# A channel loop that loads three channels ahead, in front of its gate wait

### Which function is being tuned?

```python
# x: (4, 96, 256, 256) float32; DIM = 96, HID = 192, C2 = 384, P = 8
x = einsum('oc,bchw->bohw', w_in, groupnorm(x))        # 96 -> 384 channels
xf = rfft2(8x8 patches of x) * fft_filt                # a filter for each frequency
x = irfft2(xf)
x1, x2 = split(dwconv3x3(x, w_dw))                     # 192 + 192 channels
x = gelu(relu(dwconv3x3(x1, w_dw3))) * relu(dwconv5x5(x2, w_dw5))
out = x_in + einsum('oc,bchw->bohw', w_out, x)         # 192 -> 96 channels
```

### What does the change do?

SP's order in the channel loop of the convolution stage. Three loads of d, not two, are issued ahead of the loop. In the pass for channel t SP issues the load of channel t+3, not t+2, in front of the store of channel t-1; in the first pass of a chunk that load comes behind the store and the basis loads instead. The load's own waits (y_low and border copies of channel t, whose buffer it takes) are written as before, and the ring still has three buffers. No other engine's program is touched.

```diff
-            for t in range(D_RING - 1):
+            for t in range(D_RING):
                 load(t)
             for n in range(B_RING, PIECES):
                 load_basis(n)
             for t in range(HID):
-                if t + D_RING - 1 < HID:
-                    load(t + D_RING - 1)
+                if t % CHUNK and t + D_RING < HID:
+                    load(t + D_RING)
                 if t:
                     store(t - 1)
-                if t and t % CHUNK == 0:
-                    for k in range(PIECES):
+                if t % CHUNK == 0:
+                    for k in range(PIECES if t else 0):
                         load_basis(t // CHUNK * PIECES + k)
+                    load(t + D_RING)
             store(HID - 1)
```

### What does the profiler show before the change?

One profiled execution on the slowest core, in us unless ns is written; L12 is line 12 of the kernel. 1 busy time (PEld: TensorE's weight loads), 2 busy tenths in 40 slices (PEclk: granted clock), 3 DMA queues, 4 the chain that ended last, 5 costly groups with the idle time before them and its releaser, 6 DMA issues. The chain is left out here.

```text
span 1538.0 us, 25929 instructions; the slowest of 8 cores (1525.5 to 1538.0 us)
## 1 busy us (share of the span) xinstructions
PE 1153.3 (75%) x7744; PEld 1040.3 (68%) x7744; DVE 628.9 (41%) x826; ACT 565.6 (37%) x778; POOL 355.1 (23%) x1094
## 2 busy tenths in 40 slices
PE   3877999698777776777776977777777777758877
PEld 3767999598766776777776977676777767712222
DVE  3676776333434444443332344434333433312222
ACT  2554666332333333333332333333333333333333
POOL 1100000002333333333330033333333333300000
PEclk8997999899888888888888998888888888888898
DMA  9965999955555555555555645555565556589998
GB/s 240 272 173 176 335 336 331 290 166 144 146 146 145 147 144 147 148 148 154 144 152 157 177 117 147 147 146 147 143 147 148 146 148 154 137 244 307 290 298 241
DMA packets 130198, 289.42 MB, mean 188 GB/s; under 512 B 26709, under 2 KB 51882, under 8 KB 130048
## 3 DMA queue, kind: packets, MB, share of 16 engines
q1 hardware_dynamic: 122896, 262.79, 62.7%
q0 software_dynamic: 3360, 11.80, 3.0%
q10 hardware_dynamic: 3808, 13.17, 2.3%
HBM read 194.70 MB, written 93.00 MB: 187 GB/s over the span
## 5 line engine op out<-in xcount | busy, mean ns | idle before, releaser
L520 PE MATMUL psC<-y_high,mat_high 128*128 128x256 f32 x1152 | 383.4, 333 | 251.4 <-DVE mat_low L605 237.8
L601 DVE TENSOR_TENSOR y_low<-d,y_high 128x1024 fp32r<-128x1024 f32 x192 | 236.7, 1233 | 535.4 <-ACT y_high L563 459.3
L520 PEld LDWEIGHTS psC<-y_high,mat_high 128*128 128x128 f32 x1152 | 259.3, 225 | 259.6 <-issue 259.5
L563 ACT CAST y_high<-d 128x1024 fp32r<-128x1024 f32 x192 | 201.0, 1047 | 583.4 <-DMA d<-y_d 558.3
L520 PE MATMUL psC<-y_high,mat_low 128*128 128x256 f32 x1152 | 363.6, 316 | 0.0
L520 PE MATMUL psC<-y_low,mat_high 128*128 128x256 f32 x1152 | 363.3, 315 | 0.0
L520 PEld LDWEIGHTS psC<-y_high,mat_low 128*128 128x128 f32 x1152 | 260.4, 226 | 0.0
L520 PEld LDWEIGHTS psC<-y_low,mat_high 128*128 128x128 f32 x1152 | 258.7, 225 | 0.0
L714 PE MATMUL psD<-g,w_out 96*96 96x512 f32 x268 | 142.5, 688 | 45.6 <-ACT g L695 39.2
L648 POOL COPY shared<-d 128x64 f32<-128x64 f32 x192 | 55.1, 287 | 496.9 <-DMA d<-y_d 455.4
L508 PE MATMUL psC<-feat,shared 112*128 112x192 f32 x768 | 130.1, 333 | 26.0 <-DMA shared<-in_basis 25.9
(11 more groups left out here) (89 smaller groups left out, 1421.0 us busy)
## 6 DMA issues: line engine op xcount, KB each, us to landing
d<-y_d SPq DMA_DIRECT2D x384, 271.8 KB, 4.3
y_d<-y SPq DMA_DIRECT2D x64, 544.0 KB, 5.7
g<-g_d SPq DMA_DIRECT2D x33, 768.0 KB, 20.0
shared<-in_basis SPq DMA_DIRECT2D x96, 224.0 KB, 2.8
g_d<-shared SPq DMA_DIRECT2D x192, 104.0 KB
y_d<-y SPq DMA_DIRECT2D x64, 272.0 KB, 5.0
xp<-in_x_patches SPq DMA_DIRECT2D x17, 768.0 KB, 12.2
xr<-in_x_tiles SPq DMA_DIRECT2D x33, 384.0 KB, 17.0
```

The source lines that it names most:

```text
L520: pe.matmul(out[:, j * NT:(j + NJ - 1) * NT], mat[mk][:, t // 2 % 2, start:start + 128], parts[yk][:, q % 2 * (NJ - 1) * NT:(q % 2 + 1) * ...
L563: act.copy(split(y_high, t % H_RING), own_patches(t)).then_inc(high_set, 1)
L601: v.tensor_tensor(split(y_low, t % L_RING), own_patches(t), split(y_high, t % H_RING).bitcast(F32), ALU.subtract).then_inc(low_set, 1)
```

### How fast was the old version?

| What | Value |
|---|---|
| Time, median of 3 runs | 1534.47 us (1533.28 to 1535.53) |
| Profiled execution, its own time | 1539.52 us |
| Its span, slowest core | 1538.0 us (cores 1525.5 to 1538.0 us) |
| TensorE matmul busy | 1153.3 us, 75% |
| VectorE busy | 628.9 us, 41% |
| ScalarE busy | 565.6 us, 37% |
| GpSimd busy | 355.1 us, 23% |
| First and last load of d | 297.0 and 1335.0 us |
| Load of d, issue to landing | 3.3 / 4.3 / 7.5 us (least, median, most) |

### Did it help?

The edit saved 17.6% of the run time.

The changed kernel takes 1263.84 us (median of 4 runs, 1260.3 to 1266.94) against 1533.88 us (4 runs, 1533.18 to 1535.53) of the kernel before: a ratio of 0.8238, 95% interval 0.8214 to 0.8261, or 270 us less. The profiled execution took 1264.78 us, with a span of 1263.2 us.

The account below looks back on a forecast made before the run. A ring of waits, 9.46 us per two channels, was taken as the bound; passing three, with later landings, gives 7.1 us a pair. Saving 2.36 us x 96, less 2 us, is 225 us: 1309 us, range 1255 to 1375 us.

Parts of the forecast that it names:

- a ring and not an engine set the pace: In the channel loop, waits from gate t-2 through store, load, cast and y_low to gate t take 9.46 us per two channels.
- the same ring would pass three channels: In the channel loop, the load after gate t-2 becomes that of t+3, giving 9.46 x 2/3 = 6.3 us a pair.
- loads would land 1 us later as the DMA share rose above 0.8: Loads of d in the channel loop: landings about 1 us later, as the DMA share rises above 0.8.
- The forecast pair of 7.1 us: Time for two channels of the loop after the change, 2.36 us less than 9.46 us, over 96 pairs.
- The lower end of the range, 1255 us: Whole kernel time if a pair of channels in the loop takes 6.5 us.
- The upper end, 1375 us: Whole kernel time if loads of d land 2 us later still.
- several floors near 6 us would keep it off 6.3 us: In the channel loop, three floors near 6 us a pair, among them TensorE 6.0 and DMA 5.7, not all met.
- The way to a slower kernel: SP's load waits hold back stores, gelu's buffers and gate if GpSimd lags; 0.2 us a pair more makes 1553 us; chance 0.02.

### Why was the prediction right, and what it sized wrongly?

The main cause: SP issued each load of d behind the gate of an earlier channel, and so gate, store issue, load, landing, cast, y_low and the next gate made a ring of waits. Before the change one lap of 9.46 us passed two channels; after it a lap of 9.72 us passes three. A pair of channels fell from 9.45 to 6.48 us, 2.97 us; over 96 pairs that would be 285 us, the loop from its first y_low to its last shrank by 272.5 us, and the time fell by 270 us.

**That a ring and not an engine set the pace: right.** In 440 us of the loop before the change SP's queue waited 236.3 us, for gates alone. With one of TensorE's three passes left out of the kernel before, a pair stayed at 9.45 us and the time at 1536.27 us beside 1543.47 us. With a wait that lengthened the way from gate to load by 2.1 us, a pair grew by 1.74 us and the time by 153 us.

**That the same ring would pass three channels: right.** The cast done twice in the changed kernel, 1.05 us more in each lap, lengthened a pair by 0.59 us; at two channels a lap it would be about 1 us, and if the ring had not bound, about none. With the third load issued ahead of the loop and every load in the loop left behind the store, as before, the kernel took 1544.15 us beside 1543.47 us of the kernel before: how many loads are started at the outset does not count, their place in SP's order does.

**That loads would land 1 us later as the DMA share rose above 0.8: wrong in size.** The share did rise, from 0.59 to 0.86, but a load, from its issue to the landing of both its transfers, went from 5.13 to 5.31 us in the mean, and a whole lap grew by about 0.3 us (9.72 us for 9.46 us). The forecast pair of 7.1 us was 6.48 us; that 0.6 us over 96 pairs is 60 us, some more than the gap between the forecast 1309 us and the measured 1263.84 us. Two thirds of the old lap, 6.3 us, with a small addition would have been the better sum. The lower end of the range, 1255 us, stood for pairs of 6.5 us and was so nearly the right one. The upper end, 1375 us, was said to stand for landings 2 us later still; by the prediction's own reckoning two thirds of 2 us over 96 pairs would add 128 us to 1309 us, so that the range was too narrow for its own condition. Since landings hardly grew, that slip did not matter.

**That several floors near 6 us would keep it off 6.3 us: not what held it.** The prediction took the least times of a pair that TensorE (6.0 us) and the DMA engines (5.7 us) allow for limits that would not all be met. With each load moved one store earlier still, so that no gate stood in the ring, the pair came down to 5.85 us and the kernel to 1199.5 us, with a DMA share of 0.93 and TensorE busy 97% in 260 us of the loop. What the changed kernel had left to give was in the ring. Whether TensorE holds the loop past that, or the shorter ring from one y_low to the load into the same buffer and the next y_low, is open: SP still waited for y_low before 63 of 89 loads.

**The way to a slower kernel, stores held back by a load that waits for GpSimd: did not come.** SP's queue in the changed kernel waited only for the gate, 89.3 us in 280 us of the loop, and there never for border copies or y_low. Order in SP can do such harm all the same: with the added wait for a landed store the changed kernel took 1656.54 us, since each store was then held behind the landing of the one before.

**TensorE's clock is a consequence.** The granted clock of the loop is 0.86 in the kernel before, 0.98 in the changed one, and 0.70 where a pass was left out and the pauses grew; its two levels are 1.2 and 2.4 GHz, and in these three kernels the mean falls as TensorE pauses more. The Trainium skill (TensorE: Matmul & The Clock Gate, What's actually happening) says that the array is throttled by default and that activity releases it; the traces agree, with these three numbers. The time did not follow the clock: 0.70 and 0.86 go with the same 9.45 us a pair.

The Trainium skill (Perfetto Trace Analysis, Optimization Strategy) says of a gap that repeats through a stretch that it can mean too few buffers. Here more buffers were not needed: with three buffers of d before and after, the pause that TensorE made for mat_low fell from 2.6 to 0.4 us a pair by the order of SP's issues alone. A fourth buffer might have done it too, since the loop before the change issued the load of t + D_RING - 1 ahead of the store, and that would then be channel t+3; no run has it.

### What carries over to other kernels?

Where every engine idles at a steady beat, follow one lap of waits through the timeline, from an event back to the same event of a later tile, and count the tiles that it passes: the period is the lap over that count, and a transfer issued in program order behind another tile's result belongs to the lap. Of the three places tried here for a load, the best was the one where its buffer comes free; a store's wait in front of it ties it to work that it does not need. The ring could also be opened at its other link of program order, by another place of the gate in VectorE's order, or by stores issued from another engine; no run here tried either. Before adding a wait to an engine that issues transfers in order, look at what stands behind it: the wait may close a shorter ring of its own.

### What did the runs show of the hardware?

Single transfers landed hardly later as the DMA engines filled up: medians of 4.3, 4.4 and 4.5 us at shares of 0.59, 0.86 and 0.93, with 149, 215 and 239 GB/s on a core. A load of two transfers, the second issued 0.5 us after the first, had landed whole after 5.1, 5.3 and 5.7 us in the mean. With fewer instructions TensorE's busy time fell less than their number: a fifth fewer (1888 for 2432) took 6% less (297.04 for 316.67 us), while the granted clock fell from 0.86 to 0.70.
